# A decoder layer whose second batch divides its cross attention's values, not its probabilities

### What does this kernel compute?

```python
x = x + self_attention(layernorm(x))             # rope, causal, 16 heads of 64
x = x + cross_attention(layernorm(x), ctx_1024)  # the part that changes
x = x + ffn(layernorm(x))                        # quantised products, conv over tokens, silu

def cross_attention(query, ctx):                 # H = 16 heads of Hd = 16
    Q, K, V = proj(query, Wq, bq), proj(ctx, Wk, bk), proj(ctx, Wv, bv)
    scores = einsum('bhqd,bhkd->bhqk', Q, K) / sqrt(Hd)
    attn = softmax(scores, axis=-1)
    y = einsum('bhqk,bhkd->bhqd', attn, V)
    return y.transpose(0, 2, 1, 3).reshape(B, S, D) @ Wo.T + bo
```

### Which lines change?

For batch 1 alone, the probabilities stay unscaled. Behind the value products TensorE multiplies a tile of ones (128 x 32) with the same transposed probabilities, into the other half of the same bank, so that all 32 rows of a head hold its row sums. VectorE takes the inverse of the sums, multiplies the values with it, and makes the high and the low part. The accumulated row sums of ScalarE, the small reciprocals, GpSimd's scaling and ScalarE's high part are left out for that batch. The quotient and the inverse lie in the buffer of the context. One more wait stands ahead of ScalarE's copy of the transposed feed-forward input.

```diff
--- before.py
+++ after.py
@@ -779,6 +779,8 @@
     q_lo = sb("q_lo", [P, NG, T], f32r)
     k_mix = sb("k_mix", [P, NG, T], f32r)
     v_tok = sb("v_tok", [P, TT, H, SLOT])
+    ones = sb("ones", [P, SLOT])
+    y_quot, sums_inv = ctx_in[:, 0, :], ctx_in[:, 1, :]
     yt = [sb("yt_hi", [P, NG, T], f32r), sb("yt_lo", [P, NG, T], f32r)]
 
 
@@ -786,7 +788,8 @@
     score_banks = [core.score[0], core.pair[1], core.score[1]]
 
     consts_loaded = sem("consts_loaded")
-    v_cleared = sem("v_cleared")
+    v_cleared, ones_made = sem("v_cleared"), sem("ones_made")
+    inv_done, quot_done, quot_hi_done = (sem(name) for name in ("inv_done", "quot_done", "quot_hi_done"))
     bias_made = sem("bias_made")
     ctx_loaded = count("ctx_loaded", 16)
     stats_step = count("stats_step", 2)
@@ -844,6 +847,10 @@
     def flat(ap):
         return ap.rearrange("p a b -> p (a b)")
 
+    def divided_late(b, h):
+
+        return b + h // 16 == B - 1
+
     def t_slot(b, h):
         return (16 * b + h) % SLOTS_T
 
@@ -922,9 +929,10 @@
         def start():
             wait_for_moves(pool)
             nc.gpsimd.memset(v_tok[:, :, :, :].rearrange("p t h c -> p (t h c)"), 0.0).then_inc(v_cleared, 1)
+            nc.gpsimd.memset(ones[:, :], 1.0).then_inc(ones_made, 1)
 
         def step(b, t, first, live, more):
-            if t >= 1 and live or t == 0 and not first:
+            if (t >= 1 and live or t == 0 and not first) and not divided_late(b, t - 1):
                 normalise(b, t - 1)
             if more and t == CTX_STEP:
                 split_ctx(b + 1)
@@ -996,10 +1004,10 @@
                     at = slice(T * q, T * q + T)
                     last = nc.scalar.activation(prob[:, t % 4, at], s_bank(b, t)[:, at], ACT.Exp,
                                                 bias=nmax[:, t % 4, q:q + 1],
-                                                accum_out=den[:, t % 4, q:q + 1])
+                                                accum_out=None if divided_late(b, t) else den[:, t % 4, q:q + 1])
                 last.then_inc(exp_done.sem, 1)
             h = t - V_LAG
-            if h % 4 == 3 and (h < 0 and not first or h >= 0 and live):
+            if h % 4 == 3 and (h < 0 and not first or h >= 0 and live) and not divided_late(b, h):
                 g = h // 4
                 act.wait_ge(pv_done.sem, pv_done.after(b, g + 1))
                 if b * 4 + g >= 4:
@@ -1071,6 +1079,23 @@
                                            k_sign[:, u, :, :].bitcast(f32), ALU.mult,
                                            ALU.add).then_inc(k_mix_done.sem, 1)
 
+        def divide_values(b, g):
+
+            dve.wait_ge(pv_done.sem, pv_done.after(b, g + 1))
+            dve.wait_ge(ctx_lo_done.sem, ctx_lo_done.after(B, 0))
+            nc.vector.reciprocal(sums_inv, y_bank[:, T:2 * T]).then_inc(inv_done, 1)
+            dve.wait_ge(inv_done, g % 4 + 1)
+            nc.vector.tensor_tensor(y_quot, y_bank[:, 0:T], sums_inv,
+                                    ALU.mult).then_inc(quot_done, 1)
+            dve.wait_ge(quot_done, g % 4 + 1)
+            dve.wait_ge(o_ready.sem, o_ready.after(b, g - 3))
+            nc.vector.tensor_scalar(yt[0][:, g % 4, :], y_quot, bias_v[:, g % 4:g % 4 + 1], None,
+                                    ALU.add).then_inc(quot_hi_done, 1)
+            dve.wait_ge(quot_hi_done, g % 4 + 1)
+            nc.vector.scalar_tensor_tensor(yt[1][:, g % 4, :], y_quot, bias_v[:, g % 4:g % 4 + 1],
+                                           yt[0][:, g % 4, :].bitcast(f32), ALU.add,
+                                           ALU.subtract).then_inc(y_lo_done.sem, 1)
+
         def output(b):
 
             dve.wait_ge(o_ready.sem, o_ready.after(b, 4))
@@ -1110,6 +1135,9 @@
             h = t - V_LAG
             if h % 4 == 3 and (h < 0 and not first or h >= 0 and live):
                 g = h // 4
+                if divided_late(b, h):
+                    divide_values(b, g)
+                    return
                 dve.wait_ge(y_hi_done.sem, y_hi_done.after(b, g + 1))
                 nc.vector.scalar_tensor_tensor(yt[1][:, g % 4, :], y_bank[:, 0:T], bias_v[:, g % 4:g % 4 + 1],
                                                yt[0][:, g % 4, :].bitcast(f32), ALU.add,
@@ -1212,7 +1240,8 @@
 
         def transposes(b, h, first):
 
-            pe.wait_ge(prob_done.sem, prob_done.after(b, h + 1))
+            prob_made = exp_done if divided_late(b, h) else prob_done
+            pe.wait_ge(prob_made.sem, prob_made.after(b, h + 1))
             if h >= 2 or not first:
                 done = (pt_even_done, pt_odd_done)[h % 2]
                 pe.wait_ge(done.sem, done.after(b, h // 2))
@@ -1240,6 +1269,12 @@
                 for n in range(4):
                     last = mm(y_bank[SLOT * n:SLOT * n + SLOT, 0:T], v_tok[:, k, (h + n) % 16, :],
                               prob_t[:, t_slot(b, h + n), T * k:T * k + T], start=(k == 0), stop=(k == 1))
+            if divided_late(b, h):
+                pe.wait_ge(ones_made, 1)
+                for k in range(TT):
+                    for n in range(4):
+                        last = mm(y_bank[SLOT * n:SLOT * n + SLOT, T:2 * T], ones[:, :],
+                                  prob_t[:, t_slot(b, h + n), T * k:T * k + T], start=(k == 0), stop=(k == 1))
             last.then_inc(pv_done.sem, 1)
 
         def output(b, g, first):
@@ -1511,6 +1546,7 @@
         def copy_xt(b):
 
             act.wait_ge(xt_ready.sem, xt_ready.after(b, 1))
+            act.wait_ge(row1_ready.sem, row1_ready.after(b, 1))
 
             act.wait_ge(h_ready.sem, h_ready.after(b, 0))
             nc.scalar.copy(flat(xq_t[:, :, :]), xt_banks[b][:, 0:KT * T]).then_inc(xt_done.sem, 1)
```

### Where does the old version spend its time?

How to read it: one execution, slowest core, us unless ns; L and a number is a source line. 1 busy time by engine, 2 the same in 40 slices (tenths; PEclk the granted TensorE clock), 3 DMA queues, 4 the chain that set the end, 5 groups by cost and what they waited for, 6 DMA issues and landing times.

```text
span 227.0 us, 4333 instructions; the slowest of 8 cores (224.0 to 227.0 us)
## 1 busy us (share of the span) xinstructions
PE 196.5 (87%) x1406; PEld 147.3 (65%) x1406; DVE 155.6 (69%) x400; ACT 129.2 (57%) x396; POOL 116.9 (52%) x210
## 2 busy tenths in 40 slices
PE   1798999999999999999999898898649799779291
PEld 1576477756765588777788686696336578669161
DVE  1159857963798338869276886577975789889832
ACT  2100334545567566978677889959675747434440
POOL 0328536771769129746627876579956362031000
PEclk9999999999999999999999999999995899999958
DMA  5864942483033085000000380000000000000002
GB/s 146 200 210 111 245 120 48 113 243 79 0 92 84 13 280 157 8 1 3 0 3 0 106 270 2 3 1 0 3 0 0 1 3 0 0 3 0 0 0 94
DMA packets 13062, 14.99 MB, mean 66 GB/s; under 512 B 2672, under 2 KB 9584, under 8 KB 13040
## 3 DMA queue, kind: packets, MB, share of 16 engines
q1 hardware_dynamic: 12848, 14.46, 22.8%
q10 hardware_dynamic: 192, 0.26, 0.5%
HBM read 10.00 MB, written 0.52 MB: 46 GB/s over the span
## 4 chain that ended last, share of the span: by engine, by line
PE 68%; DVE 12%; ACT 7%; POOL 5%; issue 4%; DMA 2%; DVEq 0%; ACTq 0%; POOLq 0%
PE out_bank L595 7%; PE pair L595 6%; PE turned L637 5%; PE score L623 4%; PE y L653 4%; PE score L1765 4%; PE turned L1225 3%; PE pair L607 3%; POOL x_prob L901 3%; PE y L1241 3%; PE out_bank L607 3%; PE out_bank L564 2%; ACT x_prob L997 2%; PE pair L623 2%; PE out_bank L566 2%
## 5 line engine op out<-in xcount | busy, mean ns | idle before, releaser
L901 POOL TENSOR_SCALAR x_prob<-x_prob,x_rden 128x256 f32<-128x256 f32 x64 | 30.1, 482 | 20.0 <-DVE x_rden L1089 20.0
L367 POOL TENSOR_TENSOR s_rotated<-s_straight,s_crossed 128x512 f32<-128x512 f32 x16 | 20.4, 1273 | 20.5 <-DVE s_crossed L496 20.4
L375 POOL TENSOR_SCALAR s_prob<-s_prob,s_rden 128x128 f32<-128x128 f32 x32 | 17.0, 530 | 20.6 <-DVE s_rden L518 20.6
L997 ACT ACTIVATE x_prob<-score,x_nmax 128x256 f32<-128x256 f32 x44 | 20.7, 491 | 5.8 <-DVE x_nmax L1084 5.7
L1225 PE MATMUL turned<-ident,x_prob 128*128 128x128 f32 x128 | 21.1, 292 | 1.4 <-ACT x_prob_t L990 0.8
L435 ACT ACTIVATE s_prob<-score,s_nmax 128x128 f32<-128x128 f32 x21 | 7.8, 373 | 24.7 <-DVE s_nmax L512 24.7
L1225 PEld LDWEIGHTS turned<-ident,x_prob 128*128 128x128 f32 x128 | 14.3, 145 | 7.2 <-issue 3.6
L512 DVE TENSOR_REDUCE s_nmax<-score 128x1 f32<-128x128 f32 (+1 forms) x42 | 12.8, 346 | 7.2 <-PE score L626 7.2
L595 PE MATMUL out_bank<-s_xt,s_wqk 128*128 128x256 f32 x64 | 17.4, 420 | 0.1
L595 PE MATMUL pair<-s_xt,s_wqk 128*128 128x256 f32 x64 | 15.6, 386 | 0.6 <-DVE s_crossed L496 0.6
L1084 DVE TENSOR_REDUCE x_nmax<-score 128x2 f32<-128x512 f32 x22 | 14.9, 679 | 1.7 <-PE pair L1209 1.7
(11 more groups left out here) (203 smaller groups left out, 612.6 us busy)
## 6 DMA issues: line engine op xcount, KB each, us to landing
s_kq<-s_rotated SPq DMA_DIRECT2D x60, 64.0 KB, 2.0
s_wqk<-a_w_qk SPq DMA_DIRECT2D x8, 256.0 KB, 6.4
f_w_in<-f_w SPq DMA_DIRECT2D x2, 1024.0 KB, 8.8
s_wv<-a_w_v SPq DMA_DIRECT2D x2, 512.0 KB, 7.0
x<-x SPq DMA_DIRECT2D x2, 256.0 KB, 5.5
x<-a_w_o SPq DMA_DIRECT2D x1, 512.0 KB, 4.6
s_stage<-a_w_o SPq DMA_DIRECT2D x1, 512.0 KB, 6.0
x_prob<-c_w_k SPq DMA_DIRECT2D x1, 512.0 KB, 5.4
```

The costliest lines, as they stand in the source:

```text
L367: nc.gpsimd.tensor_tensor(rotated[:, g % 2, :, n % 2, :], straight[:, n % 2, :, :], crossed[:, n % 2, :, :], ALU.add).then_inc(rotated_don ...
L375: nc.gpsimd.tensor_scalar(pr[:, 0:P], pr[:, 0:P], rden[:, h % 4, 0:1], 1.0, ALU.mult, ALU.mult)
L901: last = nc.gpsimd.tensor_scalar(pr, pr, rden[:, h % 4, q:q + 1], 1.0, ALU.mult, ALU.mult)
L997: last = nc.scalar.activation(prob[:, t % 4, at], s_bank(b, t)[:, at], ACT.Exp, bias=nmax[:, t % 4, q:q + 1], accum_out=den[:, t % 4, q:q ...
```

### How fast was the old version?

| | |
|---|---|
| time, median of 3 runs | 243.51 us (227.52 to 246.06) |
| profiled execution | 228.75 us, span 227.0 us on the slowest core (224.0 to 227.0) |
| TensorE busy | 196.5 us (87%) |
| VectorE busy | 155.6 us (69%) |
| ScalarE busy | 129.2 us (57%) |
| GpSimd busy | 116.9 us (52%) |
| chain that ended last | PE 68%, DVE 12%, ACT 7%, POOL 5%, issue 4% |

### Faster or slower?

The kernel now needs 4.8% more time.

The changed kernel took 238.94 us (median of 4 runs, 238.51 to 239.91). The kernel before, with one more run, took 235.83 us (227.52 to 246.06); its two times of 243.51 and 246.06 us are of the kind of a later 246.59 us, in which two cores ran at a granted clock of 0.84 and 0.86 and the others at 0.96 to 0.97, so the two kernels are compared without them, by 227.52 and 228.15 us. The ratio is 1.0481, 95% interval 1.0462 to 1.05: slower by 4.8%, or 11 us.

The account below looks back on a forecast made before the run. No engine alone was taken to bound batch 1's cross attention, but a chain of waits between all four. Costs of 3 to 4 us less what is given back made plus 0.7 us: from 243.51 to 244.2 us, range 225 to 248 us.

Parts of the forecast that it names:

- the sign of its sum: Batch 1's cross attention: costs of plus 3 to 4 us, less what is given back, net plus 0.7 us, so slightly slower.
- Each of VectorE's four passes was priced at 0.48 us: Division in each group: four dependent 128x256 operations on VectorE, reciprocal included, 0.48 us each, some 2.0 us in all.
- the way to the other side: TensorE's clock at 170 us: denser work keeps it from falling, 2.5 us back; with all of ScalarE's 3 us, 239.5 us.
- the low end of the costs, 3 us: Batch 1's four groups: lower bound of the plus 3 to 4 us summed for the added work.
- The last two groups were to cost 2 us, less 1.4 us for earlier transposes: Last two groups of batch 1: 2 us added, less 1.4 us as their transposes start earlier.
- The second group was to lose 2 to 3 us: Slow stretch near 176 us: sums end 1 to 1.9 us later, division takes 2.0 instead of 1.0 us.
- the first 0.5 us: First group of batch 1: it finds idle time, so the added work costs plus 0.5 us.
- The products with ones were sized at 4.9 us of TensorE: TensorE in batch 1: sixteen added records a group, 1.2 us at the mean, 4.9 us in all.
- What was removed would give back 3 us: Batch 1: half of ScalarE's 3 us of reads, and 1.5 us where TensorE waited for GpSimd, come back.

### Why the prediction came out where it did

The measured slowdown is 4.8% (ratio 1.0481, 1.0462 to 1.05), 11 us; the forecast was 0.7 us more and a change within 2% as the likeliest, with 0.19 for a slowdown beyond that. Only the sign of its sum was right. Its 244.2 us lies above the 238.94 us because it started from 243.51 us, and the stated range of 225 to 248 us held the result because it had been drawn over the scatter of the times before. That it held is luck: the sum had 0.7 us of a loss of 11 us.

**The main cause is the four reciprocals of 128x256 on VectorE, 1.76 us each.** With a plain pass of the same shape in their place (0.42 us) and everything else as changed, the kernel took 230.81 us instead of 238.94 us; by ratios to the kernel before 1.0103 instead of 1.0481, 8.6 us of the 11 us. With the products with ones left out in both, the same exchange was worth 6.3 us (1.0018 against 1.0296).

- *Each of VectorE's four passes was priced at 0.48 us, the reciprocal too.* This is the step that failed. The other three took 0.42, 0.35 and 0.48 us; the reciprocal took 1.76 us, and a group's chain 3.1 us (177.41 to 180.54 us) instead of 2.0 us. The page and the trace before had reciprocals of 128x2 alone, 0.15 to 0.17 us. Between the two shapes lie 1.6 us for 254 elements, 6.3 ns each; a plain pass grows from 0.17 us (128x2) to 0.42 us, 1.0 ns each. The Trainium skill, VectorE: DVE Perf Modes, section "First, the fixed hardware budget", says that a reciprocal is an iterated divide with a repeat count of 8. By that and 1.0 ns it would be 2.2 us, an estimate; the trace agrees that it is several times a plain pass, and its 1.76 us decides.
- *The clock was named as the way to the other side: denser TensorE work would keep it up.* It went the other way. TensorE got more work and also a new wait, 6.0 us in four pieces, for the divided values. On the slowest core the granted clock was 0.73 at 195 to 200 us, where it had been 1.00 from 180 to 200 us before, and the convolution took 4.04 us instead of 2.75 us. With filler products in the last two waits and nothing else changed, the kernel took 237.05 us instead of 238.94 us, ratio 1.0387: 2.1 us of the loss, net of the fillers' own time, are this late fall. The clock has two levels, 0.5 and 1.0 in the windows (1.2 and 2.4 GHz); a value between is a window that holds both. The 239.5 us named for this way also took the low end of the costs, 3 us; from a net of 0.7 us the same gains give 240.2 us.
- *The last two groups were to cost 2 us, less 1.4 us for earlier transposes.* They cost most of the loss. The delay against the kernel before grew from 2.6 us at the third group's values (185.10 against 182.53 us) to 4.95 us at the fourth's and 9.6 us at the first turn of the activations. In each of these groups the products with ones take 1.05 us, TensorE waits for the low part (1.27 and 1.89 us before the two output products), and the convolution behind the last one ran on the low clock.
- *The second group was to lose 2 to 3 us, the first 0.5 us.* The first lost nothing by the time the second's values started, and the second 2.8 us. That agrees, partly by luck, since its division took 1.1 us more than priced. Part of that was made up by the clock, which rose again during the sums: 16 records with ones took 1.56 us where 16 with values took 1.94 us.
- *The products with ones were sized at 4.9 us of TensorE.* The records show 1.05 us a group at full clock. Leaving them out gave 4.2 us (ratio 1.0296 against 1.0481), and only 1.9 us with the plain pass in place (1.0018 against 1.0103). They stand right ahead of the division, so that their end delays it.
- *What was removed would give back 3 us, and 1.4 us by earlier transposes.* With the removal alone, nothing divided, the kernel took 224.65 us, ratio 0.9831: 3.9 us. That term was sized well; the runs don't part it.

The account by ratio, at 228.2 us: removal 3.9 us less; the passes on VectorE and the loss of ScalarE's help 4.3 us more; products with ones 1.9 us; reciprocals 8.6 us. The sum is 11 us. It depends on the order in which parts are added, since with reciprocals in place the ones cost 4.2 us. The added wait ahead of ScalarE's copy is in all these runs, also in the one of 224.65 us, so by itself it isn't where the loss lies. Of the 8.6 us, the reciprocals' greater length explains 4 x 1.34 = 5.4 us at most. The clock has a part, which is shown for the late fall alone (2.1 us). The earlier fall, around 170 us, is in the kernel before too. From 160 to 185 us the mean clock of the eight cores was 0.80 in the changed kernel and 0.89 with the plain pass, in one execution each, and with the products with ones left out in both, 0.77 and 0.90. What that cost stays open.

### What carries over to other kernels?

Price an operation by a row of the same operation at the same size: a reciprocal of two columns says nothing on one of 256. Moving a division from small sums per row to a full tile repeats the inverse in all 32 rows of a head, and on an engine whose result TensorE waits for, each such wait may also lower TensorE's clock for the work behind it. Removing GpSimd's scalings, ScalarE's sums and the small reciprocals was worth 1.7% here, so a replacement has less than that to spend on the chain.

### What did the runs show of the hardware?

- A reciprocal on VectorE took 1758 ns for 128x256 f32 out of PSUM, a multiplication of the same shape and source 0.41 to 0.42 us, a factor of 4.2.
- More work made the kernel faster: 20 filler products on TensorE in two waits, 2.1 us less, with the granted clock at 1.00 from 195 to 205 us on every core. The Trainium skill, TensorE: Matmul & The Clock Gate, section "Part 1: The HAM clock gate (the "warmup" mystery)", has a gate of two levels that follows how busy TensorE has been; the windows at 0.50 and 1.00 agree.
- The cores of one execution of the changed kernel ended apart: cores with a mean clock of 0.978 ended at 232.8 to 233.7 us, those with 0.949 to 0.957 at 235.8 to 236.6 us.
